# Graph layers: the row of column numbers that one-hots compare with is read from PSUM instead of SBUF

## What was changed

The row of column numbers (0 to 255 in each partition) is copied once into a PSUM bank that nothing else uses in the layers, and the layers' one-hots read it there. The first two one-hots of the layers, which are built before the copy, still read SBUF. The one-hots of the attention stage (`make_narrow`) are as they were.

```diff
+    iota_ps = psum[:, BANKS, 0:W]
...
-            def make_onehot(slot, col):
-
-                nc.vector.tensor_scalar(onehot[:, slot, :], iota_free[:], loc[:, col], None, ALU.is_equal).then_inc(onehot_ready, 1)
+            def make_onehot(slot, col, columns=iota_ps):
+
+                nc.vector.tensor_scalar(onehot[:, slot, :], columns, loc[:, col], None, ALU.is_equal).then_inc(onehot_ready, 1)
...
             for t in range(AHEAD):
-                make_onehot(t, slice(t, t + 1))
+                make_onehot(t, slice(t, t + 1), iota_free[:])
...
             all_tiles(dve, first_table, True)
+            nc.vector.tensor_copy(iota_ps, iota_free[:])
             dve.wait_ge(last_ps, 1)
```

## What the kernel has to compute

```python
edge_index = jnp.stack([src, dst])          # sorted by dst
h = jnp.maximum(_layernorm(x, axis=-1), 0.0)
...
# _L1_gnn_ref, on h:
norm = (dinv[row] * dinv[col])[:, None]
for k in range(5):
    agg = jax.ops.segment_sum(x[row] * norm, col, num_segments=n)
    x = x @ W0[k].T + agg @ W1[k].T
return x
```

## Baseline

| | before |
|---|---|
| median of 3 runs | 6711.24 us (6708.61 to 6714.8) |
| profiled execution: time | 6707.03 us |
| profiled execution: span | 6705.2 us |
| PE (matmul) busy | 5142.1 us, 77% |
| DVE (VectorE) busy | 5108.7 us, 76% |
| POOL (GpSimd) busy | 4815.4 us, 72% |
| ACT (ScalarE) busy | 833.3 us, 12% |
| chain that ended last | POOL 34%, PE 22%, issue 20%, DVE 12%, DMA 5% |
| first gather of the layers, last gather | starts 1412.97 us, starts 6689.56 us |

### Profiler output for the unedited kernel

One profiled execution on the slowest core, in us unless ns is written; L12 is line 12 of the kernel. 1 busy time (PEld: TensorE's weight loads), 2 busy tenths in 40 slices (PEclk: granted clock), 3 DMA queues, 4 the chain that ended last, 5 costly groups with the idle time before them and its releaser, 6 DMA issues.

```text
span 6705.2 us, 104475 instructions
## 1 busy us (share of the span) xinstructions
PE 5142.1 (77%) x24157; PEld 4091.2 (61%) x24157; DVE 5108.7 (76%) x11928; ACT 833.3 (12%) x3020; POOL 4815.4 (72%) x5076
## 2 busy tenths in 40 slices
PE   3577777578888877777777788887888887777777
PEld 3576767466666666666665666665666665555555
DVE  5687787878888877777777777777777777777777
ACT  1466565410000000000000000000000000000000
POOL 1777777347777767777777777777777776777776
PEclk9789898799999999999999999999999999999999
DMA  3444444143333333333333333334333333333333
GB/s 119 114 120 116 111 117 112 54 137 111 112 111 111 112 102 110 111 110 110 110 108 107 110 110 110 111 110 141 111 110 111 110 110 103 110 110 110 110 110 102
DMA packets 326639, 742.18 MB, mean 111 GB/s; under 512 B 87305, under 2 KB 166590, under 8 KB 326462
## 3 DMA queue, kind: packets, MB, share of 16 engines
q0 software_dynamic: 239616, 658.04, 34.7%
q1 hardware_dynamic: 86846, 82.19, 3.7%
HBM read 686.94 MB, written 52.95 MB: 110 GB/s over the span
## 4 chain that ended last, share of the span: by engine, by line
POOL 34%; PE 22%; issue 20%; DVE 12%; DMA 5%; DVEq 4%; ACT 1%; another core or an unknown queue 0%; POOLq 0%; ACTq 0%; SPq 0%
POOL RING L398 31%; PE psum L1065 14%; PE psum L993 5%; DMA RING<-y_table,gidx 4%; POOL RING L381 3%; DVE onehot L705 2%; DVE BOTH L837 2%; DVE RING L837 2%; DVE BOTH L740 1%; PE psum L1076 1%; DVEq L228 1%; DVEq L837 1%; PE psum L926 1%; ACT RING L438 1%; PE psum L1048 1%
## 5 line engine op out<-in xcount | busy, mean ns | idle before, releaser
L398 POOL DMA_INDIRECT RING<-y_table,gidx x4160 | 3962.5, 953 | 1382.0 <-issue 1205.0
L1065 PE MATMUL psum<-RING,onehot 128*128 128x256 f32 x16640 | 3968.1, 388 | 1118.0 <-DVE onehot L705 540.0
L1065 PEld LDWEIGHTS psum<-RING,onehot 128*128 128x128 f32 x16640 | 3049.7, 191 | 2028.4 <-DVE onehot L705 1558.7
L837 DVE TENSOR_TENSOR BOTH<-BOTH,psum 128x512 f32 x2496 | 1707.8, 684 | 540.5 <-PE psum L1065 535.1
L705 DVE TENSOR_SCALAR onehot<-iota_free,loc 128x256 f32<-128x256 f32 x4162 | 1537.2, 369 | 301.4 <-PE psum L1065 206.7
L837 DVE TENSOR_TENSOR RING<-RING,psum 128x512 f32 x1664 | 1137.6, 684 | 372.2 <-PE psum L1065 368.2
L381 POOL DMA_INDIRECT RING<-att_table,gidx x832 | 801.3, 963 | 387.2 <-issue 237.9
L993 PE MATMUL psum<-onehot,RING 128*87 128x128 f32 x4992 | 725.8, 305 | 195.9 <-DVE onehot L708 113.3
L993 PEld LDWEIGHTS psum<-onehot,RING 128*87 128x87 f32 x4992 | 650.3, 177 | 255.3 <-DVE onehot L708 134.6
L438 ACT ACTIVATE RING<-RING 128x64 f32<-128x64 f32 x2496 | 598.4, 335 | 0.3
L740 DVE TENSOR_TENSOR BOTH<-BOTH,psum 87x384 f32 x832 | 456.8, 549 | 126.6 <-PE psum L993 121.8
(11 more groups left out here) (171 smaller groups left out, 1288.3 us busy)
## 6 DMA issues: line engine op xcount, KB each, us to landing
RING<-y_table,gidx POOLq DMA_INDIRECT x4160, 2.7
y_table<-ybuf SPq DMA_DIRECT2D x245, 128.0 KB, 1.9
RING<-att_table,gidx POOLq DMA_INDIRECT x832, 2.8
res_table<-RING SPq DMA_DIRECT2D x1, 6272.0 KB, 25.1
BOTH<-res_table SPq DMA_DIRECT2D x1, 6272.0 KB, 28.4
out<-BOTH SPq DMA_DIRECT2D x48, 128.0 KB
BOTH<-mask_table SPq DMA_DIRECT2D x25, 192.0 KB
RING<-in_x SPq DMA_DIRECT2D x1, 4224.0 KB, 14.7
```

The costliest lines, as they stand in the source:

```text
L398: pool.indirect_dma_start(rows[:, t % BODY, :], None, table, bass.IndirectOffsetOnAxis(ap=gidx[:, t:t + 1], axis=0)).then_inc(rows_landed[ ...
L837: return nc.vector.tensor_tensor(t, t, agg[:, b, :].rearrange("p (w f) -> p w f", w=2), ALU.add)
L1065: last = nc.tensor.matmul(agg[:, s, w * D:(w + 1) * D], onehot[:, s, w * P:(w + 1) * P], rows[:, h * GROUP + s, 0:D], start=True, stop=True)
```

## Forecast, written ahead of the run

The prediction took GpSimd's gathers to bound the five layers. From 6711 us it took 33 us for shorter gathers and gaps and added 4 us for the layers' last steps, giving 6682 us, range 6664 to 6708 us.

## On the chip

Run time stayed within half a per cent, down by 0.42%.

| | before | after |
|---|---|---|
| median | 6710.18 us (6 runs) | 6683.55 us (6 runs, 6679.11 to 6684.21) |
| ratio | | 0.9958, 95% interval 0.9945 to 0.9971 |
| span of the profiled execution | 6705.2 us | 6681.6 us |
| VectorE busy | 5108.7 us | 5432.5 us |
| GpSimd busy | 4815.4 us | 4787.5 us |

A forecast was written before the change was run, and what follows sets the result against it.

The forecast's parts named there:

- the sum: Whole kernel: 6711 us, less 33 us gained by the gathers, plus 4 us lost at the layers' ends, gives 6682 us.
- Gathers set the pace: In the five layers, GpSimd's 4160 gathers set the pace, busy 3962.5 us, about 1.25 us per step each.
- The dearer one-hot is hidden: VectorE in the layers: 0.13 us more per step stays under the gathers, except 4 us in the layers' last steps.
- The size of the one-hot from PSUM: VectorE in the layers: a one-hot takes 0.48 us when reading PSUM, against 0.35 us from SBUF.
- The gathers lose 7 ns each, 29 us: Layers' 4160 gathers: each becomes at least 7 ns shorter, from a mean of 953 ns, 29 us in all.
- The further 4 us from shorter gaps between gathers: GpSimd in the layers: the gap between gathers (mean 0.305 us) may shrink too, raising the gain from 29 to 33 us.
- A one-hot that reads PSUM at the slower pace leaves the gathers alone: Layers: such a one-hot was expected not to lengthen gathers, as an add that reads PSUM does not (gather 0.95 us).
- Where they collide: Layers: a gather ending while a one-hot runs was read as lengthened, 1.01 us against a median of 946 ns.
- The row that misled: Layers' timeline: the gather starting at 3000.94 ends while a one-hot runs; it takes 1.01 us, that one-hot 0.38.
- The slower way that was named: Layers: one-hots still write SBUF and collide as before, backlog costs 10 us, 6721 us; slower by over 0.2% had chance 0.10.

## Afterwards

### Why the prediction was right, and where it misread the collision

The measured 6683.55 us lie 1.6 us from the 6682 that were forecast. The main cause of the gain: a one-hot built at the fast pace from SBUF (0.35 us for 256 columns) held up indirect gathers of GpSimd that started while it ran, and one that reads the column numbers from PSUM (0.48 us) doesn't. Of the 450 long gathers of the kernel before (over 965 ns) 433 had such a one-hot running at their start, and these took 64 ns longer in the mean; the kernel with the change has 9 long ones, and at 8 of these it was a copy from SBUF to SBUF, in the dense part, that ran. The gathers, which set the pace of the layers, lost 28.9 us of busy time in sum (3962.5 to 3933.6), and the kernel 26.6 us. With the one-hots cut to one element each the kernel took 6684.17 us, the same as with the change: all that one-hots could cost the gathers is gone. That forecast and result lie so close is in part luck: the sum took 4 us too much for the gain and 2.8 us too much for the loss, and these offset each other.

Point by point:

- **Gathers set the pace: right.** They and the fixed gap of 0.30 us before each take 1.25 us of every step. Over five variants of the one-hot, from 6684 to 6812 us, the time followed the gathers' sum within 6 us. At no time before or after did a gather wait for the ring: the longest wait for TensorE is 0.3 us.
- **The dearer one-hot is hidden: right, and more so than forecast.** One-hots take 458 us more in all (1995.5 - 1537.2), none of it in the time between gathers. VectorE needs 0.99 us from one one-hot to the next, where 1.03 were forecast, of the 1.25 us of a step. For the ends of the five layers the sum had 4 us; GpSimd's waits there went from 116.4 to 117.6 us, and the stretch after the last gather is 15.6 us in both, so 1.2 us.
- **The size of the one-hot from PSUM: right.** 0.48 us was forecast from a tensor_scalar of that shape that reads PSUM, and 480 ns was measured.
- **The gathers lose 7 ns each, 29 us: right, 28.9 us.** The further 4 us from shorter gaps between gathers did not come: gaps that waited for nothing or for TensorE are 1265.6 us before and 1265.7 after. So 28.9 gained and 1.2 lost give 27.7 us (28.9 - 1.2); 27.6 was measured from the first gather of the layers to the last.
- **A one-hot that reads PSUM at the slower pace leaves the gathers alone: right for PSUM; the slower pace is not the reason.** With one-hots that were slower too (423 ns) but took two inputs from SBUF, the kernel took 6811.98 us, 102.7 more than before. Nor is it the longer step: with the fast one-hots kept and a copy of 0.22 us put behind each, the kernel took 6741.23 us, 31.9 more.
- **Where they collide: wrong.** The prediction said that a gather is lengthened when it ends inside a one-hot. It is lengthened at its start, by a one-hot that began shortly ahead and still runs over 0.13 us into the gather: the extra time is the one-hot's end, counted from the gather's start, less 129 ns in the median. One-hots follow each other at 0.90 us and a gather lasts 0.95, so one that overlaps the start is nearly always followed by one that overlaps the end; the pair was read by its wrong half. Where only the late one was there (none begun in the 0.30 us ahead), none of 43 gathers was long; where one began 0.23 to 0.10 us ahead, 420 of 557.

The row that misled, with what stands ahead of it, from the timeline of the kernel before:

```profile
3000.80 0.34 DVE L705 TENSOR_SCALAR onehot<-iota_free,loc 128x256 f32<-128x256 f32 x1
...
3000.94 1.01 POOL L398 DMA_INDIRECT RING<-y_table,gidx  x1 [0.30 <-issue]
...
3001.69 0.38 DVE L705 TENSOR_SCALAR onehot<-iota_free,loc 128x256 f32<-128x256 f32 x1
```

and a gather of the same kernel that has only the late one-hot:

```profile
3139.42 0.94 POOL L398 DMA_INDIRECT RING<-y_table,gidx  x1 [0.30 <-issue]
...
3140.19 0.35 DVE L705 TENSOR_SCALAR onehot<-iota_free,loc 128x256 f32<-128x256 f32 x1 [1.61 <-PE psum L1065]
```

The misreading cost nothing in this forecast, since the change takes every fast one-hot of the layers away. It would have cost in others. With half of the one-hots reading SBUF again, those built in even steps, the kernel took 6685.5 us; with the other half, those of odd steps, 6700.2 us. Gathers come in groups of four that pace the steps, so it is mostly the same one-hots that fall at a gather's start: in the kernel before 424 of the 557 were of odd steps, and 306 of the 450 long gathers are the fourth of their group.

The Trainium skill's page SBUF — State Buffer, section "Who interferes with whom", says that VectorE's second pair of SBUF ports is GpSimd's only one, and that when VectorE runs in a two-port mode, whichever of the two issues first holds the pair for its whole instruction. The traces agree in the main: a gather waits until the one-hot ends (begun 0.14 us ahead, 0.34 us long, 0.07 us lost; with 0.32 us of a one-hot from PSUM running into it, nothing lost). But a one-hot that began less than 0.08 us ahead held up none of 528 gathers before. The Trainium skill's page VectorE: DVE Perf Modes, section "Why PSUM operands drop a tier", says that an input in PSUM rules the two-port mode out; 348 ns against 479 in the median agree with it.

The slower way that was named, one-hots from PSUM colliding as before because they still write SBUF, is ruled out: of the 575 gathers of the kernel after with such a one-hot begun 0.23 to 0.10 us ahead, not one was long.

### What to carry to other kernels

Where GpSimd's indirect gathers set the pace, look at what VectorE is running as they start. A one-input operation that works in SBUF alone, or an operation with two inputs in SBUF, can hold a gather up even though both engines have idle time. This isn't tied to one-hots: with these cut to one element, 60 of the 61 long gathers that were left had started while a copy of 128x256 numbers from SBUF to SBUF ran. Giving a one-input operation its constant input from PSUM makes it slower (0.35 to 0.48 us) and harmless, which pays as long as VectorE has room in the step (the timeline has 0.99 us from one one-hot to the next, of 1.25). When two engines run in a near rhythm, sort all events by their distance before naming the collision: one pair seen in a timeline fits both ends.

### What the runs showed of the hardware that was not expected

```profile
2000.81 0.95 POOL L398 DMA_INDIRECT RING<-y_table,gidx  x1 [0.30 <-issue]
2001.33 0.54 DVE L705 TENSOR_SCALAR onehot<-iota_free,loc 128x256 f32<-128x256 f32 x1
```

```profile
2595.41 0.95 POOL L398 DMA_INDIRECT RING<-y_table,gidx  x1 [0.30 <-issue]
...
2595.95 0.42 DVE L705 TENSOR_TENSOR onehot<-iota_free,loc 128x256 f32<-128x256 f32 x1
```

- A copy of 64 columns from PSUM to PSUM behind each fast one-hot raised the long gathers from 450 to 697 and the time to 6741.23 us. Most of them (541) still wait for a one-hot's end. But one-hots that began less than 0.08 us ahead of a gather held up 163 of 342 there, and none of 528 without the copies. Why they do is open.
